# A decoder layer's FFN: weights split earlier, work moved between engines, and quantised tiles turned by transposing DMAs

### What is the reference?

```python
def _L0_ffn_ref(x, weight, weight_scale, bias):      # x: layer norm of the running sum
    scale = jnp.maximum(jnp.max(jnp.abs(x)) / FP8_MAX, SCALE_EPS)      # FP8_MAX = 448
    x_q = (x / scale).astype(jnp.float8_e4m3fn).astype(jnp.float32)
    w = weight * weight_scale
    out = jnp.einsum('bsi,oi->bso', x_q, w) + bias
    return out
...
x = x + _L0_ffn_ref(_layernorm(x, axis=-1), L0_ffn_weight, L0_ffn_weight_scale, L0_ffn_bias)
```

### What was edited?

- The weight's rows are loaded and split in the convolution's last channel (by ScalarE and VectorE), into buffers that the convolution no longer needs; the FFN finds both halves in SBUF. The identity is loaded once for the whole kernel.
- The inverse deviation of each row is computed in the convolution, channel by channel, instead of at the start of the FFN for all.
- In the FFN ScalarE normalises the rows (from a `gain` and a `shift`), three tiles ahead; VectorE adds the bias in place; GpSimd has no work in a tile.
- The quantised tile is turned by a transposing DMA from SBUF to SBUF into one of four buffers, two tiles ahead, in place of TensorE's transposes and ScalarE's copy. The rows of a tile are loaded once the result of the tile whose buffer they take is computed.
- SyncE's loop over the tiles is unrolled.

```diff
 # convolution, SyncE: in the last channel
+            def load_weights():
+                sp.wait_ge(v_filled, nh)
+                sp.wait_ge(sk_filled, nh)
+                for i in range(2):
+                    sp.wait_ge(x2_out[i], 16 * (nh // 4))
+                for n, k in enumerate(W_ORDER):
+                    if n == 4:
+                        sp.wait_ge(lo_done, NMADE * nh)
+                    sp.dma_start(w_rows[k], weight_T[k * P:(k + 1) * P, :]).then_inc(w_in[k], 16)
 # convolution, GpSimd
+            def norm_scale2(h):
+                pool.wait_ge(var2_done, h + 1)
+                nc.gpsimd.tensor_tensor(moments[:, h, 1:2], var2[:, 1:2], mhalf[:, :], ALU.pow).then_inc(rstd2_done, 1)
 # convolution, ScalarE: deviations(h, r), every channel, and the weight's high half in the last
+                act.wait_ge(dev_done, h + 1)
+                nc.scalar.activation(var2[:, 1:2], var2[:, 0:1], ACT.Copy, bias=LN_EPS).then_inc(var2_done, 1)
+
+            def scale_weights(k):
+                act.wait_ge(w_in[k], 16)
+                nc.scalar.activation(w_hi[:, k, :], w_rows[k], ACT.Copy, scale=wscale[:, :]).then_inc(w_hi_done, 1)
 # convolution, VectorE: the weight's low half, between the last channel's gates
+            def split_weights(n):
+                k = W_ORDER[n]
+                dve.wait_ge(w_hi_done, n + 1)
+                nc.vector.scalar_tensor_tensor(out=w_lo[:, k, :], in0=w_rows[k], scalar=wscale[:, :], in1=w_hi[:, k, :],
+                                               op0=ALU.mult, op1=ALU.subtract).then_inc(w_lo_done, 1)
...
 # FFN, SyncE
+            def turn(n, r):
+                sp.wait_ge(xq_done, n + 1)
+                wait(sp, mm_done, n - 3)
+                sp.dma_start_transpose(xqT[:, r, :, :], xq[:, r % 2, :]).then_inc(xqT_in[r], 16)
+
+            turn(0, 0)
+            turn(1, 1)
 
             def tile(n, quad, r):
-
                 if n_static(n) is None or n + NT3 < nt:
-                    wait(sp, xb_done, n)
-                    wait(sp, xq_done, n)
+                    wait(sp, res_done, n)
                     sp.dma_start(xt[:, (r + NT3) % 4, :], x2[n + NT3]).then_inc(x_in[(r + NT3) % 4], 16)
+                if n_static(n) is None or n + 2 < nt:
+                    turn(n + 2, (r + 2) % 4)
                 sp.wait_ge(res_done, n + 1)
                 sp.dma_start(rows_out[n], res[:, r % 2, :]).then_inc(stored[r % 2], 16)
...
 # FFN, GpSimd
-            nc.gpsimd.tensor_tensor(rstd[:, 0:nt], moments[:, 0:nt, 1], mhalf[:, 0:nt], ALU.pow).then_inc(rstd_done, 1)
...
-                nc.gpsimd.tensor_tensor(xb[:, r % 2, :], xt[:, r, :], bias_all[:, :], ALU.add).then_inc(xb_done, 1)
 # FFN, TensorE
-                for k in range(ND):
-                    m = nc.tensor.transpose(bankT[r % 2][:, k, :], xq[:, r % 2, k * P:(k + 1) * P], ident16[:, :])
...
             def tile(n, quad, r):
-                if n_static(n) is None or n + 1 < nt:
-                    transposes(n + 1, r + 1)
-                pe.wait_ge(xqT_done, n + 1)
+                pe.wait_ge(xqT_in[r], 16 * (quad + 1))
                 wait(pe, res_done, n - 1)
                 for k in range(ND):
                     for w in (w_hi, w_lo):
                         for c in range(2):
-                            m = nc.tensor.matmul(acc[r % 2][:, c, :], xqT[:, r % 2, k, :], w[:, k, c * 512:(c + 1) * 512],
+                            m = nc.tensor.matmul(acc[r % 2][:, c, :], xqT[:, r, k, :], w[:, k, c * 512:(c + 1) * 512],
 # FFN, ScalarE
-                nc.scalar.activation(xqT[:, r % 2, :, :], bankT[r % 2][:, :, :], ACT.Copy).then_inc(xqT_done, 1)
+            def normalise(n, quad, r):
+                act.wait_ge(x_in[r], 16 * (quad + 1))
+                wait(act, xq_done, n - 1)
+                nc.scalar.activation(zt[:, r % 2, :], xt[:, r, :], ACT.Identity, bias=shift[:, bass.ds(n, 1)],
+                                     scale=gain[:, bass.ds(n, 1)]).then_inc(z_done, 1)
 # FFN, VectorE: quantise(n, quad, r), and the bias
-                nc.vector.tensor_scalar(zt[:, r % 2, :], xt[:, r, :], moments[:, n, 0:1], gain[:, bass.ds(n, 1)], ALU.subtract, ALU.mult).then_inc(z_step, 1)
...
-                wait(dve, tr_done, n - 1)
+                if n_static(n) is None or n >= 2:
+                    dve.wait_ge(xqT_in[(r + 2) % 4], 16 * (quad + 1) if r >= 2 else 16 * quad)
                 nc.vector.tensor_tensor(xq[:, r % 2, :], zt[:, r % 2, :], power[:, r % 2, :], ALU.subtract).then_inc(xq_done, 1)
+
+            def add_bias(n, r):
...
+                nc.vector.tensor_tensor(xt[:, r, :], xt[:, r, :], bias_all[:, :], ALU.add).then_inc(xb_done, 1)
...
             def tile(n, quad, r):
                 if n_static(n) is None or n + 2 < nt:
                     quantise(n + 2, quad + (r + 2) // 4, (r + 2) % 4)
+                    add_bias(n + 2, (r + 2) % 4)
                 dve.wait_ge(mm_done, n + 1)
```

More of the change, by code:

```diff
@@ L118, with attention_phase @@
 XT_AT = {(5, 3): 0, (6, 0): 1, (6, 1): 2, (6, 2): 3, (6, 3): 4, (7, 0): 5, (7, 1): 6, (7, 2): 7}
-def attention_phase(nc, x, Wq, Wk, Wv, memory, memory_norm, memory_weight, ident_in, k_pad, toeplitz, toe_done, x1, nb):
+def attention_phase(nc, x, Wq, Wk, Wv, memory, memory_norm, memory_weight, ident, k_pad, toeplitz, toe_done, x1, nb):
     with ExitStack() as ctx:
@@ L128, in sem @@
             return ctx.enter_context(nc.semaphore(name))
-        ident = sb("a_ident", [P, P])
         w_hi = sb("a_w_hi", [P, ND, E_ALL], F16)
@@ L228, in _ @@
         def _(sp):
-            sp.dma_start(ident[:, :], ident_in).then_inc(const_in, 16)
             sp.dma_start(mixw[:, 0:1], memory_weight.rearrange("(a n) -> a n", a=1).to_broadcast([P, 1])).then_inc(const_in, 16)
@@ L340, in _ @@
         def _(pe):
-            pe.wait_ge(const_in, 16 * 6)
+            pe.wait_ge(const_in, 16 * 5)
             pe.wait_ge(ready, 3)
@@ L534, in _ @@
         def _(act):
-            act.wait_ge(const_in, 16 * 6)
+            act.wait_ge(const_in, 16 * 5)
             nc.scalar.activation(mixw[:, 1:2], mixw[:, 0:1], ACT.Exp, scale=-1.0).then_inc(mix_exp, 1)
@@ L761, in _, with filter_phase @@
             loop_first_last(dve, nb, 1, batch)
-def filter_phase(nc, k, k_pad):
+def filter_phase(nc, k, k_pad, ident, ident_in):
     with (
@@ L771, in filter_phase @@
         nc.semaphore("f_in") as k_in,
+        nc.semaphore("f_id_in") as id_in,
         nc.semaphore("f_split") as split,
@@ L789, in _ @@
         def _(sp):
+            sp.dma_start(ident[:, :], ident_in).then_inc(id_in, 16)
             sp.dma_start(kf[:, P:P + D], k).then_inc(k_in, 16)
@@ L794, in _ @@
             sp.wait_ge(k_out, 32)
+            sp.wait_ge(id_in, 16)
 def copy_toeplitz(sp, k_pad, toeplitz, toe_done, h):
@@ L810, with conv_phase @@
 NY = 2 * ND
-def conv_phase(nc, x1, ctx_in, ctx_T, k_pad, toeplitz, toe_done, skip, ident_in, group_in, x2, absmax, moments, weight_T, w_T, w_in, nh):
+W_ORDER = [4, 5, 6, 7, 0, 1, 2, 3]
+def conv_phase(nc, x1, ctx_in, ctx_T, k_pad, toeplitz, toe_done, skip, ident, group_in, x2, absmax, moments, weight_T, weight_scale, w_hi, w_lo, nh):
     NL = D // P
@@ L829, in sem @@
             return ctx.enter_context(nc.semaphore(name))
-        ident = sb("c_ident", [P, P])
         group = sb("c_group", [P, P])
@@ L849, in conv_phase @@
         dev = sb("c_dev", [P, D])
+        wscale = sb("c_wscale", [P, 1])
         sums = sb("c_sums", [P, 2])
@@ L852, in conv_phase @@
         var = sb("c_var", [P, 2])
+        var2 = sb("c_var2", [P, 2])
         mhalf = sb("c_mhalf", [P, 1])
@@ L890, in conv_phase @@
         max_done = sem("c_max_done")
+        var2_done = sem("c_var2_done")
+        rstd2_done = sem("c_rstd2_done")
+        w_in = [sem(f"c_w_in{i}") for i in range(ND)]
+        w_hi_done = sem("c_w_hi_done")
+        w_lo_done = sem("c_w_lo_done")
+        wscale_done = sem("c_wscale_done")
         block = ctx.enter_context(nc.Block())
@@ L908, in split @@
             return h * NMADE + SPLIT.index(name) + 1
+        w_rows = [u[:, 0, :], u[:, 1, :], u[:, 2, :], u[:, 3, :], vh[:, :], wv[:, :], xr[:, 0, :], xr[:, 1, :]]
         @block.sync
         def _(sp):
-            sp.dma_start(ident[:, :], ident_in).then_inc(const_in, 16)
+            sp.dma_start(wscale[:, :], weight_scale.to_broadcast([P, 1])).then_inc(const_in, 16)
             sp.dma_start(group[:, :], group_in).then_inc(const_in, 16)
@@ L952, in channel @@
                     copy_toeplitz(sp, k_pad, toeplitz, toe_done, h + TOE_AHEAD)
-                if h < 4:
-                    for k in range(2 * h, 2 * h + 2):
-                        sp.dma_start(w_T[:, k, :], weight_T[k * P:(k + 1) * P, :]).then_inc(w_in, 16)
+                if not has_next:
+                    load_weights()
                 if has_prev:
@@ L1017, in channel @@
                 sum_blocks(h, q, 2)
+                if has_prev:
+                    norm_scale2(h - 1)
                 if ahead:
@@ L1022, in _ @@
```

(150 more changed lines are left out.)

### Where does the old version spend its time?

The page is one execution under the profiler, slowest core; times in us unless marked ns, Lnnn a source line. Parts: engine busy times, 40 slices in busy tenths (PEclk is TensorE's granted clock), DMA queues, the critical chain, the costliest instruction groups (busy, mean ns, idle before and its releaser), DMA issues. The chain is left out here.

```text
span 7020.2 us, 106059 instructions
## 1 busy us (share of the span) xinstructions
PE 6702.3 (95%) x35172; PEld 3065.8 (44%) x35172; DVE 5530.8 (79%) x7167; ACT 2850.0 (41%) x3716; POOL 3599.0 (51%) x1884
## 2 busy tenths in 40 slices
PE   6999999999999999999979999999999999998899
PEld 4334443344443444434434444444444444443444
DVE  4667656676566765667679999999999999997998
ACT  2444334443334433344344444444444444443111
POOL 1554434543445433455456666666666666665333
PEclk9999999999999999999989999999999999999999
DMA  3101111011111111110132222222222222221444
GB/s 113 50 29 41 60 60 53 32 36 60 60 55 35 30 59 60 56 50 15 47 92 90 75 82 82 82 82 81 78 80 80 79 73 81 82 81 48 114 131 126
DMA packets 209133, 477.00 MB, mean 68 GB/s; under 512 B 28848, under 2 KB 123824, under 8 KB 208624
## 3 DMA queue, kind: packets, MB, share of 16 engines
q1 hardware_dynamic: 208624, 470.13, 21.5%
HBM read 305.43 MB, written 147.29 MB: 64 GB/s over the span
## 5 line engine op out<-in xcount | busy, mean ns | idle before, releaser
L994 POOL TENSOR_TENSOR c_z<-c_z 128x1024 f32<-128x1024 f32 (+1 forms) x512 | 1093.0, 2135 | 948.7 <-DVE c_z L1248 928.5
L329 POOL TENSOR_TENSOR a_base<-a_base,a_probs 128x1024 f32<-128x1024 f32 x512 | 1203.6, 2382 | 698.3 <-ACT a_probs L591 698.3
L669 DVE TENSOR_REDUCE a_max<-a_ps 128x1 f32<-128x512 f32 x2048 | 1318.3, 683 | 177.1 <-PE a_ps L390 174.1
L1054 PE MATMUL c_y<-c_u_hi,c_toe 128*128 128x512 f16 x3584 | 1359.2, 379 | 8.4 <-DVE c_z L1248 4.8
L1055 PE MATMUL c_y<-c_u_lo,c_toe 128*128 128x512 f16 x3584 | 1359.1, 379 | 0.0
L1056 PE MATMUL c_y<-c_u_hi,c_toe 128*128 128x512 f16 x3584 | 1358.9, 379 | 0.0
L591 ACT ACTIVATE a_probs<-a_score 128x1024 f32<-128x1024 f32 x768 | 785.6, 1024 | 513.0 <-PE a_score L470 475.5
L1240 DVE TENSOR_TENSOR c_u_lo<-c_u,c_u_hi 128x1024 f16<-128x1024 f32 x512 | 871.9, 1712 | 3.0 <-ACT c_u_hi L1145 3.0
L1145 ACT ACTIVATE c_u_hi<-c_u 128x1024 f16<-128x1024 f32 x512 | 540.2, 1055 | 659.1 <-DVE c_u L1222 648.1
L390 PE MATMUL a_ps<-a_ks,a_qs 96*128 96x512 f16 x2048 | 728.8, 387 | 78.2 <-DVE a_max L669 69.9
L1248 DVE TENSOR_TENSOR c_z<-c_y,c_cT 128x512 f32<-128x512 f32 x1024 | 669.1, 677 | 95.1 <-PE c_y L1056 95.1
(11 more groups left out here) (147 smaller groups left out, 10657.1 us busy)
## 6 DMA issues: line engine op xcount, KB each, us to landing
c_toe<-toeplitz_halves SPq DMA_DIRECT2D x64, 704.0 KB, 5.5
a_xin<-in_x SPq DMA_DIRECT2D x16, 2048.0 KB, 7.9
a_xres<-in_x SPq DMA_DIRECT2D x16, 2048.0 KB, 8.2
a_qs<-a_qk_hi SPq DMA_DIRECT2D x512, 64.0 KB, 2.0
x_rows<-a_xres SPq DMA_DIRECT2D x16, 2048.0 KB, 6.8
c_xr<-x_rows SPq DMA_DIRECT2D x64, 512.0 KB, 7.1
c_cT<-in_ctx_T SPq DMA_DIRECT2D x64, 512.0 KB, 3.7
c_cr<-in_ctx SPq DMA_DIRECT2D x64, 512.0 KB, 5.1
```

The source lines that it names most:

```text
L329: nc.gpsimd.tensor_tensor(base[:, g % 2, heads, :], base[:, g % 2, heads, :], block_of(g, t)[:, heads, :], ALU.add).then_inc(added, 1)
L669: nc.vector.reduce_max(maxima[:, g % 2, chunk, c:c + 1], bank[:, :], AX_X).then_inc(freed, 1)
L994: nc.gpsimd.tensor_tensor(zz[:, :, 0:width], zz[:, :, 0:width], zz[:, :, width:2 * width], ALU.add).then_inc(tree_step, 1)
L1054: nc.tensor.matmul(out[:, :], w_hi, hi[:, cols], start=first, stop=False, skip_group_check=True)
```

### How fast was the old version?

| | before |
|---|---|
| time, median of 3 runs | 7016.6 us (7009.06 to 7028.11) |
| the profiled execution's own time | 7022.02 us |
| its span | 7020.2 us |
| PE busy over the span | 6702.3 us (95%) |
| DVE busy | 5530.8 us (79%) |
| POOL busy | 3599.0 us (51%) |
| ACT busy | 2850.0 us (41%) |
| DMA bytes | 477.00 MB, mean 68 GB/s |

### What was predicted before the run?

The prediction took TensorE alone to set the FFN's pace after the change. From 7017 us it took 60 for the tiles and 18 for the start and added 2 for the convolution: about 6941 us, range 6918 to 7130.

### Faster or slower?

The kernel now needs 0.97% less time.

The changed kernel takes 6943.56 us (6931.92 to 6961.41, 4 runs) against 7017.43 us before: a ratio of 0.9903, with a 95% interval of 0.9882 to 0.9924, so 74 us or 1.0% faster. Its profiled execution took 6938.26 us, with a span of 6936.4 us.

A forecast was written before the change was run, and what follows sets the result against it.

The forecast's parts named there:

- the collision: FFN tiles: VectorE's mask pass and GpSimd's bias addition hold each other up, 2.72 us against 0.70 in the first tile.
- the transposes leave TensorE's path: FFN tiles: transposes go to the DMA queue, leaving TensorE 6.92 us of matmuls a tile; 0.94 us a tile less.
- So TensorE alone sets the pace: FFN tiles: with VectorE at 6.3 us, TensorE's 6.92 us a tile is the limit; 64 tiles gain 60 us.
- VectorE was rightly costed: FFN tiles: VectorE has two passes of about 0.70 us and four of about 1.22, 6.3 us a tile.
- The start's gain: FFN's start: power (10.57 us) and weight halves (9.58 us) leave, row load and first turn remain; 18 us gained.
- The convolution, for which 2 us more were allowed: Convolution: one tiny ScalarE and one GpSimd operation more a channel, 2 us added.
- The queue was no limit: FFN's DMA queue: busy 48.6%, 3.8 us a tile for 1 MB; up to 3.1 us more would fit under TensorE.
- The strongest alternative of the prediction: FFN: transposing DMA at an eighth of plain rate, 7.6 us, tile 11.4, kernel about 7225; no own chance, slower overall 0.31.
- Its price on the queue: FFN's DMA queue: a quarter of a MB more a tile for the transposing DMA, 1 us at the plain rate.

### Why was the prediction right?

The prediction was 6941 us and the time 6943.56. The mechanism was right, but that the sum came so close is luck: its terms were off by 12 us one way and by 10 the other.

**The main cause is that VectorE's tile became shorter, and most of that is one collision that ended.** Before the change VectorE's six passes added up to 7.87 us a tile (0.80 + 2.72 + 0.69 for the three with one array as input, 3 x 1.22 for the others), the whole of the 7.86 us. Of that, 2.03 us were the mask pass held up by GpSimd's bias pass. The two lines of the kernel before, 6560 to 6960 us, that stand beside the mask pass (2719 ns) in this sum:

```profile
L1546 DVE TENSOR_SCALAR g_zt<-g_xt,moments,g_gain 128x1024 f32<-128x1024 f32 x51 | 41.0, 803 | 0.0
L1550 DVE TENSOR_SCALAR g_power<-g_power 128x1024 f32<-128x1024 f32 x51 | 35.4, 694 | 1.7
```

With the bias alone moved from GpSimd to VectorE the mask pass fell from 2719 to 694 ns, a tile from 7.86 to 7.36 us, and the 64 tiles by 32.1 of the 47.7 us that the whole change saved there, although VectorE got a pass of 1.22 us more. The trace of the kernel before shows the collision itself (a stretch of the timeline: start, us, engine, line):

```profile
6702.25 2.78 POOL L1461 TENSOR_TENSOR g_xb<-g_xt,g_bias 128x1024 f32<-128x1024 f32 x1 [5.07 <-DVE g_res L1568]
...
6702.86 2.72 DVE L1548 TENSOR_SCALAR g_power<-g_zt 128x1024 uint32<-128x1024 uint32 x1
```

GpSimd's pass ends at 6705.03 us, VectorE's at 6705.58, 0.55 us later; alone it takes 0.69. That is how a pass looks that is held until GpSimd is done. The Trainium skill, page "SBUF — State Buffer", section "Who interferes with whom", has this as a rule: VectorE and GpSimd share a pair of SBUF ports, whoever comes first holds it for a whole instruction, and `tensor_scalar` can be of the kind that needs it. This trace agrees, with 2.72 us against 0.69.

The prediction read the collision from the first tile, where the mask pass took 0.70 us "before GpSimd had any" bias to add. That is not quite so: GpSimd had added the bias to two tiles by then, but was done at 6489.97 us, before that mask pass began at 6491.41, so the reading holds. And these two passes hit another operation, the scale's first step on VectorE, on 128 x 64 numbers:

```profile
6485.32 4.65 POOL L1461 TENSOR_TENSOR g_xb<-g_xt,g_bias 128x1024 f32<-128x1024 f32 x2
```

```profile
6485.38 2.38 DVE absmax L1520
```

With the bias alone moved to VectorE this step took 0.23 us, and the stretch from the last row statistic to the first matmul 38.4 us instead of 40.5. So moving the one bias pass gained 34 us in all.

The other work moved off VectorE, the normalisation, shows no gain that can be told apart: the 64 tiles took 470.9 us with the bias alone moved, and 472.4 in the changed kernel with TensorE's transposes put back; in both TensorE was the limit. No run took the normalisation out alone. By an estimate from the rows above VectorE would need 7.07 us a tile with it (6.27 + 0.80), above TensorE's 6.92, so it can count only once TensorE no longer transposes.

**That the transposes leave TensorE's path was right, and mis-sized.** The prediction counted whatever stood above TensorE's 6.92 us of matmuls, 0.94 us a tile, as gain; from the trace before, the eight transposes took 0.62 us of it. Where TensorE was the limit and still transposed (the kernel before with the bias alone moved, and the changed kernel with TensorE's transposes put back), the chain shows 0.45 us for the eight; the 0.62 was measured behind a wait of TensorE (0.33 us in the timeline at 6701.03 us). With TensorE's transposes put back into the changed kernel the 64 tiles took 472.4 us against 455.3: the transposing DMAs are worth 17.1 us. Put alone into the kernel before, they changed nothing that the times can show (ratio 0.9993, interval 0.9981 to 1.0006), since VectorE was the limit there, busy 353.7 of 360 us.

**"So TensorE alone sets the pace" was the step that failed.** It gave 6.92 us a tile and 60 us for 64; measured were 7.11 us and 47.7 us. VectorE was rightly costed (6.27 us against 6.3), but the new order of buffers was not looked at: a tile's rows wait for the result of an earlier tile, and load, normalisation, passes and result made a ring of 14.27 us for two tiles. With the bias in buffers of its own and the rows loaded a tile earlier, a tile took 6.95 us and the chain was TensorE alone. That 0.17 us a tile, 10.8 us in all, is what the step left out.

**The start's gain was put too low.** 18 us were forecast for GpSimd's power (10.57 us) and the weight's halves (9.58 us) taken out of the FFN's start, less something for the row load and the first turn; 25.5 were measured. From the last row statistic to the first matmul the kernel before took 40.5 us and the changed one 15.0. The sum left out what else stood in that chain, in the kernel before (start, us, what):

```profile
6495.35 0.73 DVE g_zt L1546
...
6509.72 1.03 PE g_t L1480 x8
...
6510.77 1.03 ACT g_xqT L1512
```

The scale's small operations (5.2 us, 6485.38 to 6490.57) now run beside the row load, the second tile's five passes (4.7 us, 6495.35 to 6500.05) beside the first tile's turn, and the first tile's transposes and copy (2.1 us) are gone. Against these and the 20.2 us of power and halves stand the row load (3.32 us) and the turn (3.19 us). The convolution, for which 2 us more were allowed, took 2906.6 us before and 2905.7 after, so what moved into it was free: TensorE sets its time (busy 2798.3 of the 2800 us from 3600 on, in the kernel before). The errors, 12 us too much in the tiles and 10 too little in the start and the convolution, cancelled.

**The queue was no limit, as forecast.** The strongest alternative of the prediction, a transposing DMA so slow that the kernel would take 7225 us, did not come. A turn lands 3.5 us after its issue, and tiles are turned two ahead. Its price on the queue was forecast at 1 us of the 16 engines and was 1.70 us (5.54 us a tile in the changed kernel, 3.84 with TensorE's transposes put back), below the 3.1 us that would fit.

### What carries over to other kernels?

When an operation takes four times as long in a loop as in a tile that runs alone, look at what another engine does in the same microseconds; moving that small pass may be worth more than moving the large ones, as here 32 of 48 us came from one bias addition. When the limit moves, trace the buffers of the new order: in place is cheap in space, but ties the next load to the last reader. And take an operation's cost from a place where its engine is the limit, since a row behind an idle stretch can be longer than what the engine would save, as 0.62 us here against 0.45.

### What did the runs show of the hardware?

A transposing DMA of a 128 x 1024 float16 tile within SBUF moves it in small packets: the changed kernel has 96,400 packets under 512 B against 28,848 before, 67,552 more, about 1,055 a tile for 256 KB. It cost 1.70 us of the 16 engines a tile, where 256 KB of the plain loads and stores, between HBM and SBUF, cost a quarter of 3.84 us, 0.96 us. The Trainium skill, page "Advanced Engine Details and Errata", section "X-Bar Transpose (TRN2)", says that transposing DMAs are as fast as regular ones; by these numbers, mixed with plain transfers on one queue, it is slower, down to nearly half as fast; put alone into the kernel before, where the queue was less crowded, it cost 1.17 us (64.0% of 7.79 us less 48.6% of 7.86). A transposing DMA also held SyncE's queue longer, 1.27 us against 0.56 for a plain 512 KB store (timeline of the changed kernel):

```profile
6706.48 1.27 SPq L1488 DMA_TRANSPOSE g_xqT<-g_xq  x1
...
6708.74 0.56 SPq L1500 DMA_DIRECT2D out<-g_res  x1
```

In the changed kernel with its rows loaded a tile earlier, 82.3% of the 16 engines' time was in use, and the loads still landed 5.9 us after their issue, against 5.6 us at 48.6% in the kernel before; TensorE waited for nothing there.
